# Multi-head cross-attention on one Trainium2 core: side work moved to later steps, the first key mask from a row of key sums, constant rows written by three engines

## The chip, the core and the metric

The kernel runs on one NeuronCore of a Trainium2 chip. TensorE (PE in the profile), VectorE (DVE), ScalarE (ACT), GpSimd (POOL) and SyncE (SP) each run their own instruction list in order and wait for one another by semaphores. DMAs are issued from the lists of SP, ACT and POOL. The metric is the device time in microseconds of one execution; lower is better. Three plain runs of the kernel before took 420.29, 420.64 and 420.75 us.

## The reference

Eight batches, 512 queries and 512 keys each, width 256, 16 heads of 16.

```python
Q = relu(queries @ Wq.T + bq); K = relu(keys @ Wk.T + bk); V = relu(values @ Wv.T + bv)
scores = einsum('bhqd,bhkd->bhqk', Qh, Kh) / sqrt(dh)
key_mask = sign(abs(keys.sum(-1)))
scores = where(key_mask[:, None, None, :] == 0.0, NEG, scores)   # NEG = -2**32 + 1
scores = where(causal == 0.0, NEG, scores)                       # lower triangle stays
attn = softmax(scores) * sign(abs(queries.sum(-1)))[:, None, :, None]
out = (attn @ Vh, heads side by side) + queries
return gamma * (out - mean) / (std(ddof=1) + EPS) + beta
```

Here `keys` and `values` are the same array `ctx_1024`, and `queries` is `x`. All in float32.

## The kernel before, in words

**Stages and steps.** The main loop has stages t = 0 to 8 of 20 steps m each. In stage t the scores of batch t are made query-wise (`ps_s`, PE L933), and VectorE takes their maxima over blocks of keys (`step_max`, L725). Sixteen steps later (LAG) the same scores are made again key-wise (`scores_t`, `ps_t`, PE L957), ScalarE takes their exponential (L565), and PE multiplies them with the values (L988). So in stage t the steps 0 to 15 still work on batch t - 1. `causal` (L965) adds the triangle to both score banks.

**Side work.** After each step PE may do one job from the table `SIDE`: the projections K, Q (two halves) and V (four tiles) of batch t + 1, `KM` (the row of masked keys), `VS` (the sum of all values), `M` (the transposed maxima, two halves) and `O` (the transposed output of a group of four heads). They share one PSUM bank, `ps_side`. Through `held` a job waits until the one before it has been read out. ScalarE reads K, Q, V, M, KM and VS (`evacuate`, after the exponential and any `high` or `input_high` of that step), VectorE reads O.

**Stacks.** The score products contract over a stack of up to 55 rows: constant rows that pick a query tile (`fixed`, written by `fix_rows`), the mask row, three parts of the split-precision projections (`stack_half`, six DMAs for one half), and the maxima (`stack_maxima`, two DMAs). Step 0 and step 10 of a stage wait for both stacks, the mask and the constant rows of their half; `scores_t` waits for the maxima in steps 16 and 6. Two stacks are used in turn; the constant rows are written once into each.

**Splits.** K and Q of batches 1 to 7 are products of split operands: ScalarE makes `in_high` (`IN_STEPS`: K in step 3, Q in step 8), GpSimd `in_low` (L447). Job K0 waits for all of `in_low_K` and, once, for `w_low`; job Q0 for all of `in_low_Q`.

**GpSimd's list in stage t:** `low("Q", t, 1)`, `residual(t-2, 3)`, `input_low("K")`, `addend(t-1)`, `residual(t-1, 0)`, `input_low("Q")`, `residual(t-1, 1)`, `low("K", ., 0)`, `low("Q", ., 0)`, `value_sum` (add the bias, clip, add four tiles), `residual(t-1, 2)`, `low("K", ., 1)`, `values` (times the key mask into `v_op`), and, in stages 2 to 6, `leave(t-2)`: gamma, beta and the output DMA. VectorE's `normalise` begins in step 3 of stage t with batch t - 2 and waits for all four `residual` of it.

**Before the loop** ScalarE writes the constant rows of Q into stack 0 and VectorE those of K; ScalarE writes those of stack 1 in steps 5, 7, 8 and 9 of stage 0 (`FIX_STEPS`). The mask of batch 0 goes V, `key_masks`, `KM`, ScalarE, four DMAs of SP.

Of the kernel before, what the change touches and what calls it, by code (L numbers as in the profile page):

```python
# [132 lines left out]
def xattn(nc, xT, ctxT, x, wqT, wkT, wvT, bq, bk, bv, gamma, beta, out):  # L133
    with ExitStack() as ctx:
# [120 lines left out]
        N_CONST = 7  # L255
# [2 lines left out]
        LOW, V_OP = 2, NT + 1
# [35 lines left out]

# [771 lines left out]
```

## Time and profile before

| what | value |
|---|---|
| three plain runs, median | 420.64 us |
| the profiled execution | 424.02 us |
| its span, first to last instruction | 422.1 us |
| mean granted TensorE clock | 0.939 of full |
| busy: PE, DVE, ACT, POOL | 367.4, 315.4, 290.5, 287.1 us |

The profile comes from one execution of its own. Its busy times tell how much an engine did, not that it was the bound; for that the waits inside a stage are read. "Granted clock" is the share of TensorE's full 2.4 GHz that it was given; its low level, 0.50, is 1.2 GHz.

### The profile page before, as it was taken

Reading aid. Unit: us, or ns where it says so; the run is one execution under the profiler, and the core shown is the slowest. Engines: PE = TensorE matmul, PEld = TensorE weight load, DVE = VectorE, ACT = ScalarE, POOL = GpSimd, SP = SyncE. Lnnn points to the kernel's source line nnn. Section 1 sums busy time; section 2 is a strip of 40 time slices with the busy share of each in tenths; the row PEclk is TensorE's granted clock in tenths of the full one; section 3 lists DMA queues with packets and bytes.
Section 4 is the critical chain, followed back from the end, with each engine's and each line's share of the span. In section 5 each row is a group of like instructions: output and inputs, shape, how many; then the busy total and the mean of one; then the engine's idle time right before and its main releaser. Section 6 shows DMA issues by size and latency. Waiting matters only on the chain.

```text
span 422.1 us, 10177 instructions
## 1 busy us (share of the span) xinstructions
PE 367.4 (87%) x3860; PEld 221.3 (52%) x3860; DVE 315.4 (75%) x636; ACT 290.5 (69%) x374; POOL 287.1 (68%) x431
## 2 busy tenths in 40 slices
PE   8668599999999999899989998999989987887850
PEld 7345366656565655556555565566555544443420
DVE  4545477676789886988698877877698859887836
ACT  5278948777777776778767875777777864577641
POOL 6785358666857598839984898659983995105860
PEclk9955689999999999999999998999999997999995
DMA  5685045233522345133514253233513232000111
GB/s 187 139 220 156 0 155 179 79 100 130 177 79 86 121 137 171 51 114 115 181 54 128 82 179 126 72 134 128 180 50 104 68 126 68 2 2 5 51 50 51
DMA packets 28768, 44.70 MB, mean 106 GB/s; under 512 B 4496, under 2 KB 11280, under 8 KB 28720
## 3 DMA queue, kind: packets, MB, share of 16 engines
q1 hardware_dynamic: 26096, 39.07, 28.7%
q0 software_dynamic: 1328, 3.81, 3.2%
q10 hardware_dynamic: 1296, 1.18, 1.0%
q8 instruction: 30, 0.49, 0.5%
q14 instruction: 18, 0.15, 0.1%
HBM read 13.76 MB, written 4.19 MB: 43 GB/s over the span
## 4 chain that ended last, share of the span: by engine, by line
PE 34%; POOL 24%; DVE 19%; ACT 11%; issue 8%; SPq 2%; DMA 1%; POOLq 0%; DVEq 0%; ACTq 0%
DVE block_max L725 9%; PE ps_o L988 8%; PE ps_s L933 6%; PE ps_side L895 5%; PE ps_t L957 4%; POOL v_raw L458 4%; ACT probs L565 4%; POOL y L506 3%; POOL y L503 3%; POOL v_raw L455 3%; PE ps_side L878 3%; POOL v_op L472 3%; ACT stack_Q L639 2%; PE ps_s L965 2%; PE ps_side L912 2%
## 5 line engine op out<-in xcount | busy, mean ns | idle before, releaser
L725 DVE TENSOR_REDUCE block_max<-ps_s 128x8 f32<-128x1024 f32 x160 | 194.4, 1219 | 49.1 <-PE ps_s L965 47.7
L565 ACT ACTIVATE probs<-ps_t 128x1024 f32<-128x1024 f32 x150 | 153.4, 1023 | 75.0 <-PE ps_t L965 73.7
L988 PE MATMUL ps_o<-probs,v_op 128*32 128x512 f32 (+3 forms) x1024 | 89.7, 445 | 5.5 <-ACT probs L565 5.5
L933 PE MATMUL ps_s<-stack_K,stack_Q 53*128 53x384 f32 (+3 forms) x512 | 85.3, 393 | 8.3 <-DMA stack_Q<-parts_q 5.4
L933 PEld LDWEIGHTS ps_s<-stack_K,stack_Q 53*128 53x128 f32 x512 | 43.9, 199 | 67.4 <-issue 53.7
L957 PE MATMUL ps_t<-stack_Q,stack_K 55*128 55x384 f32 (+2 forms) x480 | 66.3, 334 | 7.0 <-ACT probs L565 6.9
L496 POOL TENSOR_TENSOR acc<-acc,base 128x256 f32<-128x256 f32 x31 | 22.7, 731 | 42.1 <-DVE acc L768 41.0
L957 PEld LDWEIGHTS ps_t<-stack_Q,stack_K 55*128 55x128 f32 x480 | 41.1, 189 | 14.9 <-ACT probs L565 13.3
L965 PE MATMUL ps_s<-triangle,select 64*128 64x128 bf16 (+1 forms) x680 | 47.4, 219 | 0.0
L439 POOL TENSOR_TENSOR parts_q<-proj_q,parts_q 128x256 fp32r<-128x256 f32 x30 | 21.2, 729 | 26.4 <-ACT parts_q L594 26.3
L965 PE MATMUL ps_t<-triangle,select 64*128 64x128 bf16 (+1 forms) x600 | 38.6, 207 | 0.0
L988 PEld LDWEIGHTS ps_o<-probs,v_op 128*32 128x32 f32 x1024 | 23.5, 108 | 26.7 <-issue 16.6
L878 PE MATMUL ps_side<-wv_sb,ctxT_sb 128*128 128x257 f32 x112 | 35.4, 443 | 1.2 <-ACT v_sum L620 0.9
L965 PEld LDWEIGHTS ps_s<-triangle,select 64*128 64x128 bf16 x680 | 20.8, 100 | 18.6 <-issue 13.0
L458 POOL TENSOR_SCALAR v_raw<-v_raw 128x256 f32<-128x256 f32 x32 | 28.0, 900 | 3.3 <-DVE no_key L718 2.7
L447 POOL TENSOR_TENSOR in_low_K<-ctxT_sb,in_high_K 128x256 fp32r<-128x256 f32 x28 | 19.5, 724 | 8.7 <-ACT in_high_K L586 8.7
L439 POOL TENSOR_TENSOR parts_k<-proj_k,parts_k 128x256 fp32r<-128x256 f32 x28 | 20.0, 735 | 6.5 <-ACT parts_k L594 6.5
L447 POOL TENSOR_TENSOR in_low_Q<-xT_sb,in_high_Q 128x256 fp32r<-128x256 f32 x28 | 19.7, 735 | 6.6 <-ACT in_high_Q L586 6.5
L878 PEld LDWEIGHTS ps_side<-wv_sb,ctxT_sb 128*128 128x128 f32 x112 | 21.0, 208 | 6.1 <-ACT v_sum L620 1.1
L490 POOL TENSOR_TENSOR base<-base,x_sb 128x256 f32<-128x256 f32 x32 | 22.5, 732 | 0.6
L572 ACT ACTIVATE oT<-ps_o,least_denom 128x512 f32<-128x512 f32 x32 | 21.8, 682 | 1.4 <-PE ps_o L988 1.4
L792 DVE BATCH_NORM_STATS2 stats<-acc 128x6 f32<-128x256 f32 x32 | 11.8, 415 | 14.6 <-POOL acc L496 14.5
(135 smaller groups left out, 613.5 us busy)
## 6 DMA issues: line engine op xcount, KB each, us to landing
stack_K<-parts_k SPq DMA_DIRECT2D x96, 128.0 KB, 2.8
stack_Q<-parts_q SPq DMA_DIRECT2D x92, 128.0 KB, 2.7
ctxT_sb<-in_ctxT SPq DMA_DIRECT2D x8, 512.0 KB, 3.5
xT_sb<-in_xT SPq DMA_DIRECT2D x8, 512.0 KB, 4.2
x_sb<-in_x SPq DMA_DIRECT2D x8, 512.0 KB, 3.5
out<-y POOLq DMA_DIRECT2D x7, 512.0 KB, 4.9
stack_Q<-parts_q ACTq DMA_DIRECT2D x4, 128.0 KB, 5.1
stack_K<-no_key_row SPq DMA_DIRECT2D x32, 8.0 KB
```

The costliest lines, as they stand in the source:

```text
L439: g.tensor_tensor(parts[o][:, 1, c], proj[o][:, c], parts[o][:, 0, c].bitcast(F32), ALU.subtract)\
L447: g.tensor_tensor(low_of[o][:, c, h], in_sb[o][:, c, h], high_of[o][:, c, h].bitcast(F32), ALU.subtract)\
L458: steps.add(g.tensor_scalar(v_raw[:, q, 0:D], v_raw[:, q, 0:D], 0.0, None, ALU.max))
L490: g.tensor_tensor(base[:, q, :], base[:, q, :], x_sb[b % 2][:, q, :], ALU.add).then_inc(base_ready, 1)
L496: g.tensor_tensor(acc[b % 2][:, :, cols], acc[b % 2][:, :, cols], base[:, :, cols], ALU.add)\
L565: nc.scalar.activation(probs[:, slot:slot + 2, :], t_banks(b, j)[:], ACT.Exp, scale=SCALE).then_inc(p_ready, 1)
L725: v.tensor_reduce(dst, ps_s[n % 2][:].rearrange("p b (c k) -> p b c k", k=P), AX.X, ALU.max)\
L878: last = mm(bank[:, 0:D + 1], ctxT_sb[:, c, i * P:(i + 1) * P], wv_sb[:, c, :], start=(c == 0), stop=(c == KC - 1))
L933: mm(banks[:, s, c:c + w], q_s[rows, pair, tile * P:(tile + 1) * P], k_s[rows, pair, 0:w], start=(k == 0), stop=False, skip_group_check=True)
L957: mm(banks[:, s, c:c + w], k_s[rows, pair, tile * P:(tile + 1) * P], q_s[rows, pair, S - w:S], start=(k == 0), stop=False, skip_group_chec ...
L965: last = mm(diagonals(banks[:, s, :], columns, e), select[rows, e, :], triangle[rows, side, :].unsqueeze(1).to_broadcast([SUB, len(columns ...
L988: last = mm(ps_o[r * VC:(r + 1) * VC, S - w:S], v_op[b % 2][:, tile, 4 * group + r, :], probs[:, slot, c:c + w], start=(tile == 0), stop=( ...
```

## The change

- The table: M of the second half goes from step 1 to 3, VS from 6 to 18, M of the first half from 11 to 13. The last stage has a table of its own, `SIDE_END`, with M in step 1.
- `key_mask` is gone. A value whose key is masked isn't zeroed any more; the mask row alone takes its weight. GpSimd clips straight from `v_raw` into `v_op` (whose column of ones is written once), and `value_sum` reads `v_op`.
- The first mask comes from two products of a column of ones with `ctxT_sb` (`KEY_SUMS`, in a bank of `ps_t`); VectorE makes `no_key_row` from it (`first_mask`), and GpSimd issues its four DMAs.
- Constant rows: ScalarE writes one band of the first half of Q, VectorE the other and all of K of stack 0; GpSimd writes the second half of Q in stack 0 and all of stack 1. `least_denom` is made later on VectorE.
- GpSimd's list: `leave(t-3)` stands behind `input_low("K")`, in stages 3 to 7; `values` stands ahead of `low("K", ., 1)`, and `value_sum` last. Blanking `v_op`, `values(0)` and `value_sum(0)` stand behind `low("Q", 0, 1)`.

```diff
-SIDE = {0: ("O", 3), 1: ("M", 1), 2: ("V", 0), 4: ("V", 1), 5: ("O", 0), 6: ("VS", 0), 7: ("V", 2), 9: ("K", 0),
-        10: ("O", 1), 11: ("M", 0), 12: ("Q", 0), 14: ("V", 3), 15: ("O", 2), 16: ("KM", 0), 17: ("K", 1), 19: ("Q", 1)}
+SIDE = {0: ("O", 3), 2: ("V", 0), 3: ("M", 1), 4: ("V", 1), 5: ("O", 0), 7: ("V", 2), 9: ("K", 0), 10: ("O", 1),
+        12: ("Q", 0), 13: ("M", 0), 14: ("V", 3), 15: ("O", 2), 16: ("KM", 0), 17: ("K", 1), 18: ("VS", 0), 19: ("Q", 1)}
+SIDE_END = {0: ("O", 3), 1: ("M", 1), 5: ("O", 0), 10: ("O", 1), 15: ("O", 2), 18: ("O", 3)}
-FIX_STEPS = {5: ("K", 1, 0), 7: ("Q", 1, 0), 8: ("K", 1, 1), 9: ("Q", 1, 1)}
...
 # SP, before the loop
-            stack_mask(0, 0)
-            stack_mask(0, 1)
...
 # GpSimd, after the constants
-            pool.wait_ge(const_ready, N_CONST)
+            stack_mask(pool, 0, 0)
+            stack_mask(pool, 0, 1)
             pool.wait_ge(ones_ready, 1)
             max_ones(pool, 0)
...
             def value_sum(b):
+                clipped = v_op[b % 2][:, :, :, 0:DH]
+                pool.wait_ge(v_op_ready, V_OP * (b + 1))
...
+            def pool_rows(o, i, hf):
+                fix_rows(g.tensor_copy, o, i, hf)
+                pool.wait_ge(fixed_in[o][i][hf], 2)
...
             def values(b):
                 if b >= 2:
                     pool.wait_ge(pv_done, (b - 1) * GROUPS * PV_STEPS)
                 for q in range(NT):
-                    g.tensor_tensor(v_op[b % 2][:, q, :, 0:DH], v_raw[:, q, 0:D].rearrange("p (h d) -> p h d", d=DH),
-                                    key_mask[:, q:q + 1].unsqueeze(2).to_broadcast([P, H, DH]), ALU.mult)\
-                        .then_inc(v_op_ready, 1)
-                g.tensor_copy(v_op[b % 2][:, :, :, DH:DH + 1],
-                              key_mask[:].unsqueeze(2).unsqueeze(3).to_broadcast([P, NT, H, 1])
-                              ).then_inc(v_op_ready, 1)
+                    g.tensor_scalar(v_op[b % 2][:, q, :, 0:DH], v_raw[:, q, 0:D].rearrange("p (h d) -> p h d", d=DH),
+                                    0.0, None, ALU.max).then_inc(v_op_ready, 1)
+            def blank_values(i):
+                steps.done(g.memset(v_op[i][:], 0.0))
+                steps.done(g.memset(v_op[i][:, :, :, DH:DH + 1], 1.0))
...
+            pool.wait_ge(const_ready, N_CONST)
+            pool_rows("Q", 0, 1)
+            low("Q", 0, 1)
+            blank_values(0)
+            pool.wait_ge(read["V"], NT)
+            values(0)
             value_sum(0)
-            steps.done(g.memset(v_op[0][:], 0.0))
-            low("Q", 0, 1)
-            values(0)
             max_ones(pool, 1)
             for o in "KQ":
                 ... w_low ...
-            steps.done(g.memset(v_op[1][:], 0.0))
+            pool.wait_ge(w_low_ready, 2)
+            for o in "KQ":
+                pool_rows(o, 1, 0)
+            blank_values(1)
             for t in range(B):
                 b = t + 1
...
                 if b < B:
                     input_low("K", b)
+                if t >= 3:
+                    leave(t - 3)
                 if t >= 1:
                     addend(t - 1)
                     residual(t - 1, 0)
...
                 if b < B:
                     low("K", b, 0)
                     low("Q", b, 0)
-                    value_sum(b)
+                    add_bias(b)
                 if t >= 1:
                     residual(t - 1, 2)
                 if b < B:
+                    steps.wait()
+                    if t == 0:
+                        for o in "KQ":
+                            pool_rows(o, 1, 1)
+                    values(b)
                     low("K", b, 1)
-                    values(b)
-                if 2 <= t < B - 1:
-                    leave(t - 2)
+                    value_sum(b)
...
 # ScalarE, before the loop
-            fix_rows(put, "Q", 0, 0)
+            fix_rows(put, "Q", 0, 0, (0,))
...
-            act.wait_ge(const_ready, N_CONST)
-            evacuate(("KM", 0), 0)
...
-            fix_rows(put, "Q", 0, 1)
+            act.wait_ge(denom_ready, 1)
...
 # VectorE, before the loop
             dve.wait_ge(fixed_ready, 1)
             fix_rows(v.tensor_copy, "K", 0, 0)
+            dve.wait_ge(fixed_ready, 2)
+            fix_rows(v.tensor_copy, "Q", 0, 0, (1,))
...
+            def first_mask():
+                dve.wait_ge(made["KM"], 1)
+                v.tensor_scalar(no_key_row[:], KEY_SUMS, 0.0, NO_KEY, ALU.is_equal, ALU.mult).then_inc(read["KM"], 1)
...
 # TensorE, before the loop
             project(0)
+            for c in range(KC):
+                last = mm(KEY_SUMS, ones[:, 0:1], ctxT_sb[:, c, :], start=(c == 0), stop=(c == KC - 1))
+            last.then_inc(made["KM"], 1)
             pe.wait_ge(const_dve, 2)
             for i in range(NT):
                 side(("V", i), 0)
-            pe.wait_ge(const_ready, N_CONST)
-            side(("KM", 0), 0)
+            pe.wait_ge(read["KM"], 1)
             project(1)
+            pe.wait_ge(const_ready, N_CONST)
```

## Rows read from the trace of the kernel before

**Rows 1.** Windows by stage: length; busy (count) PE, PEld, DVE, ACT, POOL; clock, DMA

```profile
111.41:155.12 43.71, 42.83 (x485) 26.04 (x481) 37.80 (x76) 33.68 (x46) 29.72 (x46) 1.00 0.33 112
155.12:200.70 45.58, 42.81 (x485) 25.98 (x481) 37.77 (x76) 33.91 (x46) 36.03 (x55) 1.00 0.37 118
...
246.25:292.88 46.63, 44.64 (x484) 26.92 (x480) 36.75 (x75) 33.79 (x46) 36.05 (x55) 0.96 0.36 116
```

**Rows 2.** List of waits, whole run: who <- whom, us in total, times, longest

```profile
DVE stats L792 <- POOL acc L496: 14.5, 6, 3.0
```

**Rows 3.** Timeline, POOL, end of stage 2: start, us, operation, idle before and releaser

```profile
156.48 2.80 POOL L503 TENSOR_TENSOR y<-y,gamma_sb 128x256 f32<-128x256 f32 x4
...
163.34 1.41 POOL L439 TENSOR_TENSOR parts_q<-proj_q,parts_q 128x256 fp32r<-128x256 f32 x2
```

**Rows 4.** Timeline, PE, step 6 of stage 5

```profile
261.14 0.89 PE L904 MATMUL ps_side<-v_sum_in,ones 128*128 128x256 f32 x2 [1.07 <-DVE acc L768]
```

**Rows 5.** Timeline, PE, stage 2: VS, M0 and the start of Q0

```profile
124.73 0.70 PE L904 MATMUL ps_side<-v_sum_in,ones 128*128 128x256 f32 x2
...
136.10 0.30 PE L907 MATMUL ps_side<-ident,max_parts 128*64 128x128 f32 x1 [0.40 <-DVE acc L768]
...
137.13 0.50 PE L895 MATMUL ps_side<-in_high_Q,w_high_Q 128*128 128x512 f32 x1
```

**Rows 6.** Slices of the page: granted clock in tenths, 40 equal slices

```profile
PEclk9955689999999999999999998999999997999995
```

**Rows 7.** Timeline, POOL, stage 2

```profile
119.99 2.79 POOL L447 TENSOR_TENSOR in_low_K<-ctxT_sb,in_high_K 128x256 fp32r<-128x256 f32 x4 [4.69 <-ACT in_high_K L586]
123.92 0.24 POOL L482 TENSOR_SCALAR uniform<-factor 128x4 f32<-128x4 f32 x1 [1.13 <-DVE factor L765]
...
130.38 2.82 POOL L447 TENSOR_TENSOR in_low_Q<-xT_sb,in_high_Q 128x256 fp32r<-128x256 f32 x4
```

**Rows 8.** Timeline, ACT, step 3 of stage 2

```profile
118.87 1.05 ACT L586 ACTIVATE in_high_K<-ctxT_sb 128x1024 fp32r<-128x1024 f32 x1
```

**Rows 9.** Timeline, POOL, prologue and stage 0

```profile
20.11 1.23 POOL L463 TENSOR_TENSOR v_sum_in<-v_raw 128x256 f32<-128x256 f32 x2
...
22.07 1.80 POOL L511 MEMSET v_op<- 128x2048 f32 x1
...
26.78 2.31 POOL L472 TENSOR_TENSOR v_op<-v_raw,key_mask 128x256 f32<-128x256 f32 x4
...
34.98 2.77 POOL L447 TENSOR_TENSOR in_low_K<-ctxT_sb,in_high_K 128x256 fp32r<-128x256 f32 x4
...
61.82 3.29 POOL L458 TENSOR_SCALAR v_raw<-v_raw 128x256 f32<-128x256 f32 x4
```

**Rows 10.** Timeline, PE, stage 0: first scores, K0, M0 and V3

```profile
24.43 0.80 PE L933 MATMUL ps_s<-stack_K,stack_Q 53*128 53x512 f32 x2 [5.38 <-DMA stack_Q<-parts_q]
...
42.10 0.79 PE L895 MATMUL ps_side<-in_high_K,w_high_K 128*128 128x512 f32 x1 [0.31 <-ACT v_raw L607]
...
51.34 0.42 PE L907 MATMUL ps_side<-ident,max_parts 128*64 128x128 f32 x1 [4.69 <-ACT proj_k L581]
...
56.97 1.14 PE L878 MATMUL ps_side<-wv_sb,ctxT_sb 128*128 128x257 f32 x4
```

**Rows 11.** Timeline, ACT, prologue

```profile
6.00 3.84 ACT L639 ACTIVATE stack_Q<-fixed_q 5x2048 fp32r<-5x2048 f32 x2 [1.05 <-POOL fixed_q L409]
```

**Rows 12.** Timelines of DVE and POOL, prologue

```profile
6.51 2.45 DVE L285 CAST stack_K<-fixed_k 4x2048 fp32r<-4x2048 f32 x2
...
7.88 1.18 POOL L421 COPY select<-select 64x64 bf16<-64x64 bf16 x1
...
9.87 0.23 POOL L421 COPY select<-select 64x64 bf16<-64x64 bf16 x1
```

**Rows 13.** Groups of instructions, POOL, shapes apart: count, busy us, mean ns, idle

```profile
L475 POOL COPY v_op<-key_mask 128x64 f32<-128x64 f32 x8 | 2.4, 299 | 0.0
...
L414 POOL CAST ident_b<-ident 128x128 bf16<-128x128 f32 x1 | 0.3, 289 | 0.1
```

More of the change, by code:

```diff
@@ L215, in xattn @@
         ones_in = [sem(f"ones_in{i}") for i in range(2)]
-        fixed_in = [[sem(f"fixed_in{i}{hf}") for hf in range(HALVES)] for i in range(2)]
+        fixed_in = {o: [[sem(f"fixed_in_{o}{i}{hf}") for hf in range(HALVES)] for i in range(2)] for o in "KQ"}
+        denom_ready = sem("denom_ready")
         ctx_in = sem("ctx_in")
@@ L235, in xattn @@
         mask_in = [sem(f"mask_in{i}") for i in range(2)]
+        first_mask_in = [sem(f"first_mask_in{i}") for i in range(2)]
         v_clipped = sem("v_clipped")
@@ L253, in xattn @@
         pool_steps = sem("pool_steps")
[L255 removed]
+        N_CONST = 6
         N_W = 2 * 16
         N_BLANK = 5
[L258 removed]
+        LOW, V_OP = 2, NT
         WARM = 14
@@ L279, in transposed, with fix_rows @@
             return (b, j) if 0 <= b < B else (None, j)
-        def fix_rows(put, o, i, hf):
+        def fix_rows(put, o, i, hf, subs=(0, 1)):
             rows = fixed[o].shape[0]
-            for s in range(2):
+            for s in subs:
                 put(stack[o][i][s * SUB:s * SUB + rows, hf * 4:hf * 4 + 4, :],
-                    fixed[o][:].unsqueeze(1).to_broadcast([rows, PAIRS // 2, S])).then_inc(fixed_in[i][hf], 1)
+                    fixed[o][:].unsqueeze(1).to_broadcast([rows, PAIRS // 2, S])).then_inc(fixed_in[o][i][hf], 1)
         def max_ones(eng, i):
@@ L293, in max_ones, with stack_mask @@
                               ones[0:PARTS, :].unsqueeze(1).to_broadcast([PARTS, PAIRS * NT, P])).then_inc(ones_in[i], 16)
+        def stack_mask(eng, b, hf):
+            eng.wait_ge(read["KM"], nth("KM", b))
+            if b >= 2:
+                eng.wait_ge(t_full, (b - 2) * STEPS + (hf + 1) * STEPS // 2)
+            for s in range(2):
+                row = s * SUB + MASK_ROW
+                eng.dma_start(stack["K"][b % 2][row:row + 1, hf * 4:hf * 4 + 4, :].bitcast(F32),
+                              no_key_row[:].unsqueeze(1).to_broadcast([1, PAIRS // 2, S])
+                              ).then_inc(mask_in[hf] if b > 0 else first_mask_in[hf], 16)
         def stack_half(eng, o, b, hf, chosen=(0, 1)):
@@ L450, in value_sum @@
             def value_sum(b):
-                pool.wait_ge(read["V"], nth("V", b, NT - 1))
-                pool.wait_ge(mask_ready, 2 * (b + 1))
-                if b >= 1:
-                    for q in range(NT):
-                        steps.add(g.tensor_tensor(v_raw[:, q, 0:D], v_raw[:, q, 0:D], bv_sb[:, 0:D], ALU.add))
-                    steps.wait()
-                for q in range(NT):
-                    steps.add(g.tensor_scalar(v_raw[:, q, 0:D], v_raw[:, q, 0:D], 0.0, None, ALU.max))
-                steps.wait()
+                clipped = v_op[b % 2][:, :, :, 0:DH]
+                pool.wait_ge(v_op_ready, V_OP * (b + 1))
                 if b >= 1:
@@ L466, in value_sum, with add_bias @@
                     .then_inc(v_sum_ready, 1)
+            def pool_rows(o, i, hf):
+                fix_rows(g.tensor_copy, o, i, hf)
+                pool.wait_ge(fixed_in[o][i][hf], 2)
+            def add_bias(b):
+                pool.wait_ge(read["V"], nth("V", b, NT - 1))
+                pool.wait_ge(mask_ready, b)
+                for q in range(NT):
+                    steps.add(g.tensor_tensor(v_raw[:, q, 0:D], v_raw[:, q, 0:D], bv_sb[:, 0:D], ALU.add))
             def values(b):
@@ L824, in _ @@
                 add_bias(0, i)
-            key_masks(0)
             fix_rows(v.tensor_copy, "K", 0, 1)
+            dve.wait_ge(ident_ready, 1)
+            steps.done(v.tensor_reduce(least_denom[:], ident[:, DH::VC], AX.X, ALU.add))
+            v.tensor_scalar(least_denom[:], least_denom[:], TINY, None, ALU.mult).then_inc(denom_ready, 1)
             low("K", 0, 1)
```

54 lines of the change are left out of this document (23 added, 31 removed).

## Prediction

> **How I read it.** A batch's attention takes one stage t of 20 steps m. I read the page's slices first (is TensorE the bound, at which clock), then the windows cut at the first maximum of each stage, then, inside one undisturbed and one disturbed stage, the timelines of GpSimd (POOL), TensorE (PE) and ScalarE (ACT) beside each other, and last the prologue. All sums stand against the profiled execution, 424.02 us by its own clock with a span of 422.1; the three plain runs have the median 420.64, so a result R there is R x 420.64/424.02 here.
>
> **What bounds it now.** The stage table [rows 1] is the key. Stage 2 takes 43.71 us with PE busy 42.83; stage 3 takes 45.58 with the same PE work (42.81), and GpSimd busy 6.3 us more. PE sets the pace, and from stage 3 on something adds 1.9. The list of waits names it: VectorE's `stats` waits for GpSimd's `acc`, six times, up to 3.0 us, 14.5 in all [rows 2]. GpSimd reaches that `residual` late, because at the end of stages 2 to 6 `leave` stands in its queue: from 156.48 to the next operation at 163.34 is 6.86 us [rows 3]. VectorE is in order, so its next maximum, which PE needs, waits too. Stage 5 is 1.05 longer still (46.63 against 45.58) at a mean clock of 0.96 instead of 1.00 [rows 1]: after an idle 1.07 us ahead of the L904 product that product took 0.89 where it had taken 0.70 [rows 4, 5], so the clock had gone from 2.4 to 1.2 GHz. In the slices PEclk is 5 or 6 early in the run [rows 6]: batch 0 ran mostly at 1.2 GHz.
>
> **Part 1: `leave` moves from the end of a stage to behind `input_low("K")` of the next.** The wait of `stats` goes: what is late next? In stage 2, which has no `leave`, I follow GpSimd: `in_low_K` from 119.99 (2.79), `uniform` at 123.92 after 1.13 of waiting, `in_low_Q` at 130.38 for 2.82, so done at 133.20 [rows 7]. PE's projection Q0 (step 12), which needs all four `in_low_Q`, began at 137.13 [rows 5]: slack 3.9. Behind `leave` queue `addend`, `residual(t-1, 0)` and `input_low("Q")`. 6.86 of `leave`, less the 1.13 idle that it fills, shifts them by 5.7. M1 no longer stands in step 1, so all starts 0.25 sooner: `in_low_Q` ends at 133.20 + 5.7 - 0.25 = 138.65. PE in turn comes to Q0 sooner, because what stood ahead of it moved behind: VS 0.63 (its 0.70 less overlap), M0 0.23 and the 0.40 for which M0 waited for VectorE [rows 5], and later by 0.3 (part 2): 137.13 - 1.26 + 0.3 = 136.17. PE therefore waits 2.5 us at Q0 in stages 3 to 6. The cover of 3.9 us is overdrawn.
>
> **Part 2: the other moves in the schedule.** M1 now stands in step 3. ACT reads its result only behind the step's exponential and `in_high_K` (from 118.87 for 1.05 [rows 8]), so until about 119.9; V1 in step 4 waits for that read through `held` and could begin near 119.7: +0.3 in every stage. Its DMAs (2 from SP) have until step 6, over 3 us, enough. `stack_half` of Q behind them on SP moves by some 3 us towards step 10 and keeps about 3. M0 in step 13 saves the 0.40 and has two steps to land. Dropping `key_mask` takes two small operations from VectorE and from GpSimd the clip, 3.29, and the masking, 2.31, in exchange for one clip into `v_op` of about 3.3 [rows 9]. That shortens GpSimd at a stage's end, where after `leave` has gone it has slack: nothing. VS at 18 waits for nothing (v_sum_in is a stage old). VectorE's work hides under PE's 42.8.
>
> **Stages.** Stage 2: 43.71 - 0.4 + 0.3 = 43.6. Stages 3 to 6: 43.71 - 0.4 + 0.3 + 2.5 = 46.1 each, 184.4, against 45.58 + 45.55 + 46.63 + 45.55 = 183.3 (the 200.70 and 292.88 rows of that table, not shown, have 45.55): +1.1. Clock: of the four old stalls of about 1.4 us one was followed by 1.2 GHz; after the idle 4.69 ahead of L907 [rows 10] it fell too. 2.5 in one piece lies between; I take three of four stages, each at 1.05 (what stage 5 has over stage 3) to 1.6 (half as much again, as PE has less slack behind Q0 than at L904), 1.3 taken: +3.9, ends 0 and 6.4. Stage 7 has no projections and so no Q0: only the old wait goes, 3.0 [rows 2]: -3.0 (ends -2 and -4.5). Stages 1 and 2 together +0.2. Sum without batch 0: +2.2.
>
> **Part 3: prologue and batch 0.** ACT's copies of `fixed_q` for the first half were two, 3.84 [rows 11]; one goes to VectorE, so ACT is free 1.9 sooner and the first products come at most 1.5 sooner than 24.43 [rows 10] (their inputs are the bound then). But VectorE's copies now start while GpSimd still makes `fixed_q`. The same GpSimd COPY of 64 columns took 1.18 beside VectorE's copies and 0.23 after them [rows 12]: GpSimd stood still for a VectorE copy. One such block (1.2 less what was left to run) leaves about 0.8 of the 1.5. The Trainium skill says the same in "SBUF — State Buffer", Who interferes with whom: a VectorE copy in a 2-port mode takes the port pair that it shares with GpSimd for the whole instruction; the trace agrees by the 1.18 against 0.23, and without that rule the sum would be 0.7 us lower. The first mask now comes from key sums (two 512-column products, about 1.9 on PE, in the hole in which it waited for `no_key`), and its four DMAs cost GpSimd about 3 us ahead of `fixed` copies that wait anyway.
>
> The gate is K0 of batch 1 in step 9. It needs `w_low` and `in_low_K`, which GpSimd had done by 34.98 + 2.77 = 37.75 [rows 9]; PE came at 42.10 [rows 10]. Ahead of it there now stand, after `low("Q", 0, 1)`: the blanking of `v_op`, 1.80, and the sum, 1.96 from 20.11 to 22.07, both of which used to be done before; a clip of 3.3 for 2.31 and the small COPY, 0.3 [rows 13]: +0.7; two strided memsets and their waits, 0.8; and four copies of 4 x 512 columns (K and Q, both bands). A copy's price isn't in the trace: the nearest rows are a CAST of 128 columns at 0.289, which with the COPY of 64 columns at 0.23 [rows 12] gives 0.9 ns a column, 2.0 us for 2048; and the strided COPY of 64 columns at 0.299 [rows 13], with the same fixed part 1.9 ns a column, 4.0 us. A memset of 2048 columns takes 1.80, so none is much cheaper. I take 2.0, since `fixed` is contiguous as in the CAST: 8.0 for four. In all 37.75 + 1.80 + 1.96 + 0.7 + 0.8 + 8.0 - 0.8 = 50.2. So PE starts K0 at 50.2 instead of 42.10. Not all of it is lost: PE used to wait until 51.34 behind ACT's copies of `fixed` (4.69 before L907 [rows 10]), and those are gone. From 50.2: K0 at 1.2 GHz 2.9, steps 10 to 12 at VectorE's pace 3.4, Q0 2.6, step 13 and M0 1.0, step 14 0.7: V3 begins at 60.8, where it began at 56.97 [rows 10]: +3.8; VS, then done, now follows: +0.6. Batch 0: +4.4; ends +1 (copies half as dear, or 2.4 GHz from 53 on) and +12 (4.0 a copy).
>
> The Trainium skill ("GPSIMD Engine Reference", Performance versus the Vector engine) gives about 1.8 cycles per element at 1.2 GHz as the best of its one-input loops, an estimate of 3.1 us a copy; the 512-column selects of this trace beat that, and no run here shows a copy of this size. By that price batch 0 would lose 4.4 more. It lies inside the bounds above.
>
> **Sum.** 424.02 + 2.2 + 4.4 = 430.6, which is 427.2 on the plain runs.
>
> **Rivals.** (a) Copies dear, 3 to 4 us each: +4 to +8, so 431 to 435. The strided row speaks for it (and the output is another type), the CAST against. (b) On the other side: `leave` doesn't delay Q0. If GpSimd reaches the end of `in_low_Q` at PE's time, stages 3 to 6 take 43.6: 4 x 2.5 + 3.9 = 13.9 less, 416.7, so 413.4. It decides once GpSimd's chain between `in_high_K` and Q0 is 2.5 us shorter than my sum, by an issue of the output DMA that overlaps (0.8 of the 6.86) and a PE that is itself late for other reasons. Against it: every link is a row of stage 2 or 3. (c) Cheap batch 0 and a clock that never falls: 430.6 - 3.9 - 3.4 = 423.3, so 419.9, no change. (d) The wait of `stats` stays, because another GpSimd operation holds `residual(t-2, 3)`: +2 in each of five stages, 437. Against: in stage 2, without `leave`, GpSimd idled 4.69 ahead of `in_low_K` [rows 7].
>
> **Chances.** Forecast 0.52 (own range 422 to 431), (a) 0.20, (b) 0.15, (c) 0.10, (d) 0.03. A difference under 0.2% can't be told from none. Faster takes (b) and half of (c): 0.20; within 0.2% 0.05; slower 0.75. The range 416 to 437 leaves out (b) and a little of (a) and (d).
>
> **What would show it.** Right: GpSimd's y operations after `in_low_K`; PE waiting ahead of the first product of Q0 (L895) for `in_low_Q` for about 2.5 us in stages 3 to 6, then half clock; `stats` without a wait; K0 of batch 1 released by GpSimd near 50; GpSimd's copies near 2.0. Wrong: no wait before Q0, stages of 43 to 44; copies of 1 or 4 us; K0 before 45.

## The result, and the profile after

The changed kernel takes 432.15 us in the median of four runs (431.16 to 432.57), against 420.69 for the kernel before on the same chip (420.29 to 424.16): a ratio of 1.025, 95% interval 1.0193 to 1.0307. It is slower, by 11.5 us. The forecast was 427.2 with a range of 416 to 437 and 0.75 on slower. The profiled execution took 431.87 us with a span of 430.1, against 422.1 before: 8.0 more.

First the windows cut at each stage's first maximum, as in [rows 1]: batch 0, then stages 1 to 7 (length; busy and count of PE, PEld, DVE, ACT, POOL; clock; DMA).

```profile
24.20:73.22 49.02, 31.27 (x235) 19.89 (x235) 26.90 (x38) 13.68 (x22) 42.61 (x44) 0.77 0.40 109
73.22:116.79 43.57, 42.72 (x480) 25.74 (x476) 30.62 (x47) 32.05 (x42) 30.96 (x46) 1.00 0.37 118
116.79:161.02 44.23, 43.39 (x484) 26.25 (x480) 37.50 (x74) 33.90 (x46) 27.51 (x41) 1.00 0.34 111
161.02:207.23 46.21, 43.42 (x484) 26.25 (x480) 38.64 (x74) 33.89 (x46) 33.81 (x50) 1.00 0.35 116
207.23:254.96 47.73, 44.95 (x484) 27.26 (x480) 38.60 (x74) 33.89 (x46) 33.52 (x49) 0.96 0.36 114
...
350.33:389.02 38.69, 32.59 (x426) 18.30 (x422) 33.86 (x64) 24.69 (x30) 16.50 (x25) 1.00 0.15 48
```

Stages 5 and 6, left out, take 47.69 and 47.68 at 0.96. Of the kernel before the same views gave, beside [rows 1], these windows for batch 0, stage 1 and stage 7:

```profile
25.40:68.43 43.03, 36.03 (x236) 22.68 (x236) 26.94 (x40) 32.55 (x32) 26.91 (x37) 0.68 0.45 131
68.43:111.41 42.98, 42.40 (x481) 25.77 (x477) 30.24 (x49) 31.83 (x42) 30.36 (x48) 1.00 0.36 121
...
338.44:380.62 42.18, 34.76 (x426) 19.21 (x422) 33.70 (x65) 24.41 (x30) 17.43 (x28) 0.92 0.14 46
```

The two tables give the budget of the 8.0:

| part | predicted | measured |
|---|---|---|
| up to the first maximum of stage 1 | +4.4 | 73.22 - 68.43 = +4.8 |
| stages 1 and 2 | +0.2 | 0.6 + 0.5 = +1.1 |
| stages 3 to 6, with the clock | +5.0 | 189.3 - 183.3 = +6.0 |
| stage 7 | -3.0 | 38.69 - 42.18 = -3.5 |
| behind the last maximum | 0 | 41.1 - 41.5 = -0.4 |
| sum | +6.6 | +8.0 |

The list of waits of the changed kernel has no row of `stats` behind `acc` any more [rows 2]. It has these instead:

```profile
PE ps_side L917 <- POOL in_low_K L450: 12.8, 1, 12.8
PE ps_side L917 <- POOL in_low_Q L450: 7.7, 4, 2.0
```

The first is K0 of batch 1, once; the second Q0 in stages 3 to 6, four times 1.9. GpSimd's timeline in stage 4, with `leave` behind `in_low_K`:

```profile
215.68 2.80 POOL L450 TENSOR_TENSOR in_low_K<-ctxT_sb,in_high_K 128x256 fp32r<-128x256 f32 x4 [4.52 <-ACT in_high_K L607]
218.45 2.79 POOL L513 TENSOR_TENSOR y<-y,gamma_sb 128x256 f32<-128x256 f32 x4
221.31 2.80 POOL L516 TENSOR_TENSOR y<-y,beta_sb 128x256 f32<-128x256 f32 x4
224.41 0.83 POOL L518 DMA_DIRECT2D out<-y  x1 [0.30 <-POOL y L516]
225.32 0.24 POOL L492 TENSOR_SCALAR uniform<-factor 128x4 f32<-128x4 f32 x1
...
231.69 2.79 POOL L450 TENSOR_TENSOR in_low_Q<-xT_sb,in_high_Q 128x256 fp32r<-128x256 f32 x4
```

There are 4.5 us of idle time ahead of `in_low_K` and none behind it, where TensorE waits for GpSimd's work: `in_low_Q` ends at 234.48. TensorE's timeline shows who was kept, and the clock:

```profile
234.62 0.56 PE L917 MATMUL ps_side<-in_high_Q,w_high_Q 128*128 128x512 f32 x1 [1.94 <-POOL in_low_Q L450]
234.98 0.63 PE L917 MATMUL ps_side<-in_low_Q,w_high_Q 128*128 128x512 f32 x1
```

A product of this form takes 0.40 at 2.4 GHz; behind the wait of 1.94 it takes 0.63, so the clock had gone to 1.2 GHz. That happened in stages 4, 5 and 6 and not in stage 3, after a wait of the same 1.95: 47.7 against 46.2, so 1.5 us a time. In batch 0, first TensorE's timeline at K0:

```profile
49.93 0.76 PE L917 MATMUL ps_side<-in_high_K,w_high_K 128*128 128x512 f32 x1 [12.76 <-POOL in_low_K L450]
```

and GpSimd's, with what stands ahead of the work that K0 waits for:

```profile
37.08 3.83 POOL L288 CAST stack_K<-fixed_k 4x2048 fp32r<-4x2048 f32 x2
40.97 3.83 POOL L288 CAST stack_Q<-fixed_q 5x2048 fp32r<-5x2048 f32 x2
44.86 1.80 POOL L486 MEMSET v_op<- 128x2048 f32 x1
47.01 2.77 POOL L450 TENSOR_TENSOR in_low_K<-ctxT_sb,in_high_K 128x256 fp32r<-128x256 f32 x4
```

K0 starts at 49.93 where 50.2 was forecast; a copy takes 3.83 / 2 = 1.9 us where 2.0 was taken.

### The profile page after: what moved, and what is told of

Same layout as the page of the kernel before. It is cut to its first block, busy times and chain, and to the rows that moved or that the text cites. A ratio compares the mean times of both kernels' runs of the same rounds, so it can differ in the third digit from the quotient of the medians.

```text
span 430.1 us, 10143 instructions
## 1 busy us (share of the span) xinstructions
PE 368.5 (86%) x3860; PEld 221.3 (51%) x3860; DVE 323.5 (75%) x629; ACT 270.5 (63%) x362; POOL 292.0 (68%) x407
## 4 chain that ended last, share of the span: by engine, by line
PE 46%; POOL 23%; issue 11%; ACT 9%; DVE 5%; DMA 4%; SPq 1%; ACTq 0%; POOLq 0%; DVEq 0%
PE ps_side L917 10%; PE ps_o L1014 10%; PE ps_s L959 7%; PE ps_t L983 6%; ACT probs L586 5%; POOL in_low_K L450 3%; PE ps_side L900 3%; POOL y L516 3%; POOL base L500 3%; PE ps_side L934 3%; POOL y L513 3%; POOL in_low_Q L450 3%; PE ps_s L991 2%; POOL base L495 2%; PE ps_t L991 2%
## 5 line engine op out<-in xcount | busy, mean ns | idle before, releaser
L1014 PE MATMUL ps_o<-probs,v_op 128*32 128x512 f32 (+3 forms) x1024 | 88.8, 441 | 5.5 <-ACT probs L586 5.5
L959 PE MATMUL ps_s<-stack_K,stack_Q 53*128 53x384 f32 (+3 forms) x512 | 82.9, 383 | 7.1 <-DVE block_max L743 3.6
L983 PE MATMUL ps_t<-stack_Q,stack_K 55*128 55x384 f32 (+2 forms) x480 | 67.6, 340 | 9.3 <-ACT probs L586 5.5
L959 PEld LDWEIGHTS ps_s<-stack_K,stack_Q 53*128 53x128 f32 x512 | 42.6, 193 | 55.1 <-issue 40.0
L991 PE MATMUL ps_s<-triangle,select 64*128 64x128 bf16 (+1 forms) x680 | 46.1, 215 | 0.0
L900 PE MATMUL ps_side<-wv_sb,ctxT_sb 128*128 128x257 f32 x112 | 32.8, 416 | 1.6 <-ACT v_raw L628 1.1
L481 POOL TENSOR_SCALAR v_op<-v_raw 128x256 f32<-128x256 f32 x32 | 26.4, 852 | 0.2
L917 PE MATMUL ps_side<-in_high_K,w_high_K 128*128 128x512 f32 x28 | 13.5, 482 | 15.2 <-POOL in_low_K L450 12.8
L602 ACT ACTIVATE proj_k<-ps_side,bk_sb 128x512 f32<-128x512 f32 x15 | 10.3, 689 | 23.7 <-PE ps_side L917 23.3
L474 POOL TENSOR_TENSOR v_raw<-v_raw,bv_sb 128x256 f32<-128x256 f32 x28 | 18.2, 685 | 7.2 <-DVE no_key L731 7.2
```

The source lines that it names most:

```text
L481: g.tensor_scalar(v_op[b % 2][:, q, :, 0:DH], v_raw[:, q, 0:D].rearrange("p (h d) -> p h d", d=DH), 0.0, None, ALU.max).then_inc(v_op_read ...
L900: last = mm(bank[:, 0:D + 1], ctxT_sb[:, c, i * P:(i + 1) * P], wv_sb[:, c, :], start=(c == 0), stop=(c == KC - 1))
L917: last = mm(bank, w[kind][:, c, cols], a[kind][:, c, :], start=(c == 0 and k == 0), stop=(c == KC - 1 and k == 2))
L959: mm(banks[:, s, c:c + w], q_s[rows, pair, tile * P:(tile + 1) * P], k_s[rows, pair, 0:w], start=(k == 0), stop=False, skip_group_check=True)
L983: mm(banks[:, s, c:c + w], k_s[rows, pair, tile * P:(tile + 1) * P], q_s[rows, pair, S - w:S], start=(k == 0), stop=False, skip_group_chec ...
L991: last = mm(diagonals(banks[:, s, :], columns, e), select[rows, e, :], triangle[rows, side, :].unsqueeze(1).to_broadcast([SUB, len(columns ...
```

## The experiments

All ratios are against the kernel before, run on the same chip in the same rounds (its medians there: 420.9 to 422.5 us). "m0" is the first maximum of stage 1, which is the end of what batch 0 costs.

### leave back at the stage's end (a1_leave_back)

```diff
-                if t >= 3:
-                    leave(t - 3)
...
+                if 2 <= t < B - 1:
+                    leave(t - 2)      # last in the stage, behind value_sum(b)
```

> The changed kernel with one edit undone: leave(t-2) at the end of stages 2 to 6 again. Theory (the place of leave makes the wait at Q0): that wait (four times 1.9 to 2.0 us) and the half clock after it go from stages 3 to 6, and the old wait of VectorE's stats for GpSimd's acc comes back, about 2 us in stages 3 to 7, so these stages take about 46.1 us instead of 46.2, 47.7, 47.7, 47.7, stage 7 some 3 us more: 429 to 431 in all, against 432.15. Rival (the wait at Q0 comes from the moved side work, not from leave): it stays, and the old wait is added: 436 or more.

Measured: 422.85 us, ratio 1.0028 (0.9982 to 1.0075). So the place of `leave` is worth 9.3 of the 432.15. The direction was right, the size not: the time lies 6 us below the 429 that the theory gave as its least, since I had expected the old wait of `stats` back at its old price. The window of stage 4:

```profile
204.26:248.71 44.45, 43.24 (x486) 26.26 (x483) 37.18 (x75) 33.89 (x46) 33.52 (x49) 1.00 0.35 122
```

and the row of `stats` in the list of waits:

```profile
DVE stats L810 <- POOL acc L506: 10.8, 6, 2.2
```

The wait is there, 1.8 each, but stages 3 to 6 take 44.5, only 0.3 over stage 2 (44.24). Before, six waits of 2.4 went with stages 1.9 over stage 2.

### A redundant clip added to that (d1_clip_back)

```diff
+                    for q in range(NT):
+                        steps.add(g.tensor_scalar(v_raw[:, q, 0:D], v_raw[:, q, 0:D], 0.0, None, ALU.max))
+                    steps.wait()
                     values(b)
```

> a1_leave_back (422.85; leave at the stage's end, stages 3 to 6 at 44.5) with a second, redundant clip of v_raw in place (four operations, 3.3 us) ahead of the one into v_op, which gives GpSimd at the stage's end about the work that it had before the change. Theory (leave at the end had become cheap because the change had taken a clip from the path in front of it): GpSimd's idle 2.16 ahead of low K(b, 1) is filled and leave and the residual behind it come 1.1 later, so stages 3 to 6 take 45.4 to 46, the wait of stats grows from 10.8 to 15 to 18 in all, time 427 to 430. Rival (it is cheap because of where M1 and VS now stand, not because of the length of the value path): stages stay within 0.3 of 44.5, 423 to 424.5.

Measured: 427.52, 1.0139 (1.0099 to 1.0179), stages 3 to 6 at 45.6 to 45.7. In the list of waits:

```profile
DVE stats L813 <- POOL acc L506: 16.3, 6, 3.2
```

The theory holds: 3.3 us more of GpSimd work ahead of `leave`, and the cheap place is dear again, +1.1 a stage for 0.9 more of wait. So the change had itself removed, by its shorter value path, most of what `leave` cost at the end of a stage; I had costed that shortening at nothing.

### Before, with leave alone moved (b1_leave_moved)

```diff
                     input_low("K", b)
+                if t >= 3:
+                    leave(t - 3)
                 if t >= 1:
                     addend(t - 1)
```

(and its call at the stage's end is gone)

> The kernel before with the one edit that moves leave behind input_low K of the next stage. Theory: stats no longer waits, Q0 waits for in_low_Q by 3.9 - 5.7 = 1.8 us in stages 3 to 6, half clock after most of these; stages of about 45.5 plus 1.5 where the clock falls, stage 7 shorter by 3: 419 to 423, no clear difference. Rival (the move alone is what slows the change): 425 or more. Other rival (the move alone is a gain, as the stats wait is worth 2 us a stage and nothing follows it): 410 to 412.

Measured: 422.32, 1.0027 (0.998 to 1.0073): no difference that can be told. The windows of stages 3, 5 and 7:

```profile
153.41:200.19 46.78, 44.13 (x484) 26.81 (x480) 39.13 (x75) 33.82 (x46) 36.12 (x55) 0.96 0.36 115
...
247.21:292.67 45.46, 42.87 (x484) 26.05 (x480) 39.12 (x75) 33.82 (x46) 36.09 (x55) 1.00 0.36 119
...
339.65:377.78 38.13, 32.15 (x426) 18.09 (x422) 34.06 (x64) 24.33 (x30) 17.56 (x28) 1.00 0.15 51
```

and the new row in the list of waits:

```profile
PE ps_side L895 <- POOL in_low_Q L447: 5.0, 4, 1.2
```

The wait of `stats` is swapped for one of Q0, 1.2 each, with one of 0.86 at M0 before it (TensorE's timeline of stage 5, at 272.40). A stage takes 45.46 at full clock, as before, and 46.8 to 47.0 in the three stages where 1.2 GHz followed; stage 7 gains 4.

### Before, with leave moved and the new order (b2_leave_table)

```diff
-SIDE = {0: ("O", 3), 1: ("M", 1), ..., 6: ("VS", 0), ..., 11: ("M", 0), ...}
+SIDE = {0: ("O", 3), ..., 3: ("M", 1), ..., 13: ("M", 0), ..., 18: ("VS", 0), ...}
+SIDE_END = {0: ("O", 3), 1: ("M", 1), 5: ("O", 0), 10: ("O", 1), 15: ("O", 2), 18: ("O", 3)}
```

> The kernel before with leave moved (b1, 422.3) and the new order of the side work, nothing else. Theory (the order costs 0.5 in every stage, and it brings TensorE to Q0 0.8 sooner, so that its wait for in_low_Q grows from 1.2 to about 2.0 and half clock follows it in all or three of the four stages): stages 1 and 2 +0.5 each, stages 3 to 6 at 47.6 where the clock falls, 425.5 to 428. With batch 0's +4.8 that is the changed kernel's 432. Rival (the 0.5 a stage belongs to the value path or the rows, and leave alone makes the stall): within 1 us of 422.3.

Measured: 428.1, 1.0152 (1.0095 to 1.0208), at the upper end of what I gave, with the changed kernel's own wait, 7.7 in four, and its stages: 43.59 and 44.17, then 47.72, 47.67, 46.13 and 47.59. Two of the change's parts give its whole loss in the stages.

### After, with the old order alone (f1_order_back)

```diff
-SIDE = {0: ("O", 3), ..., 3: ("M", 1), ..., 13: ("M", 0), ..., 18: ("VS", 0), ...}
+SIDE = {0: ("O", 3), 1: ("M", 1), ..., 6: ("VS", 0), ..., 11: ("M", 0), ...}
```

> The changed kernel with one part undone: the old order of the side work (M1 in step 1, VS in step 6, M0 in step 11) in the stages with a next batch; leave, the copies and all else as in the changed kernel. Theory (the order alone costs 0.6 in each of six stages, and 0.8 more at Q0 through an earlier TensorE): stages 1 and 2 at 43.0 and 43.7, the wait for in_low_Q falls from 1.9 to 1.2 each, half clock follows it still in two or three of four stages, 426 to 428. Rival (with the shorter value path the order hardly matters, and the wait of Q0 is leave's alone): stages 3 to 6 as in the changed kernel, 430 to 432. Second rival (a wait of 1.2 doesn't bring half clock here): stages 3 to 6 at 45.4 to 45.6, 422 to 424.

Measured: 424.17, 1.004 (1.0005 to 1.0075). Stages 1 and 2 at 42.97 and 43.70, Q0 waits 5.0 in four, stages 3 to 6 at 46.88, 47.00, 45.45, 46.98: the first theory, in every window. The time is below its 426 to 428, since the profiled execution was the slowest of ten (426.72; the others down to 420.79). The ends differ in the granted clock, 0.958 at 420.79 and 0.935 at 426.72, but not all between them does: 424.17 had 0.936 and 426.4 had 0.939.

### After, with the copies for stack 1 back on ScalarE (e1_rows_scalar)

```diff
-            for o in "KQ":
-                pool_rows(o, 1, 0)          # and the pair for half 1
...
+                    if t == 0 and m in FIX_STEPS:
+                        fix_rows(put, *FIX_STEPS[m])
```

> The changed kernel with one part undone: the four copies of fixed rows for the second stack are ScalarE's again (steps 5, 7, 8 and 9 of stage 0). Theory (these copies on GpSimd are what batch 0 lost): in_low_K starts near 39.5 instead of 47.01, K0 of batch 1 at 42 instead of 49.93, TensorE waits 3 to 5 us behind ScalarE's copies in the next steps as in the kernel before, and the first maximum of stage 1 comes at 68 to 70 instead of 73.2; the other stages and their stalls stay: 427 to 429. Rival (the loss is in the other edits of the prologue, the key sums and the fixed rows of the first stack): first maximum of stage 1 at 72 to 73, 431 to 432.

Measured: 427.35, 1.0156 (1.0083 to 1.023); m0 at 69.03, and from there on the stages of the changed kernel to 0.1. TensorE's timeline at K0 and Q0 of batch 1:

```profile
40.90 0.77 PE L915 MATMUL ps_side<-in_high_K,w_high_K 128*128 128x512 f32 x1 [1.84 <-POOL in_low_K L451]
...
49.92 0.80 PE L915 MATMUL ps_side<-in_high_Q,w_high_Q 128*128 128x512 f32 x1 [3.01 <-ACT proj_k L598]
```

Against the changed kernel's profile the four copies cost 73.22 - 69.03 = 4.2 us on GpSimd more than on ScalarE, though TensorE does wait for ScalarE's (3.01). But batch 0 varies from one execution to the next. a1 does the same work there as the changed kernel, and its window for batch 0 ends 1.3 sooner:

```profile
22.90:71.89 48.99, 33.28 (x237) 21.07 (x235) 26.90 (x39) 14.01 (x22) 42.71 (x44) 0.72 0.46 124
```

(d1's ends at 71.96). So the copies cost between 2.9 and 4.2 us. The rest of the new prologue and the value path together are worth nothing that shows: b2, without them, and this kernel have the same ratio to 0.001, each known to some 0.6%.

### After, with two of the copies later (a2_rows_late)

```diff
-                pool_rows(o, 1, 0)      # was ahead of blank_values(1)
+                if t == 0:              # now behind input_low("Q", 1)
+                    for o in "KQ":
+                        pool_rows(o, 1, 0)
```

> The changed kernel, with GpSimd's four copies for the first half of stack 1 moved behind in_low_Q of stage 0 (leave as in the changed kernel). Theory (the copies hold K0 of batch 1): in_low_K ends near 42 instead of 49.8, K0 starts there instead of 49.93, and stage 1 starts 5 to 7 us sooner: 425 to 427. Rival (the copies are covered, something else holds batch 0, the clock or the DMAs of the stacks): K0 sooner, but stage 1 starts within 2 us of before: 430 to 432.

Measured: 429.33, 1.0185 (1.0143 to 1.0227), between the two theories. K0 comes at 41.31, 8.6 sooner, but m0 at 70.19, only 3.0 sooner. TensorE waits further on, by its timeline:

```profile
57.58 0.80 PE L985 MATMUL ps_t<-stack_Q,stack_K 55*128 55x512 f32 x2 [5.64 <-DMA stack_Q<-max_rows]
```

and SP's queue shows behind what:

```profile
45.62 8.78 SPq L320 DMA_DIRECT2D stack_K<-parts_k  x6
54.44 1.45 SPq L356 DMA_DIRECT2D stack_Q<-max_rows  x2
```

The copies now stand ahead of `low("K", 1, 0)`, for which SP's six transfers of K wait, and the maxima's transfers are queued behind those.

### leave in two parts (a6_split)

```diff
+                if t >= 3:
+                    leave(t - 3)        # times gamma
                 if b < B:
                     input_low("K", b)
-                if t >= 3:
-                    leave(t - 3)
+                if t >= 3:
+                    leave_out(t - 3)    # plus beta, and the output DMA
```

(on top of the two later copies)

> The changed kernel with the copies late (as in the second run) and leave in two parts: gamma before in_low_K, where GpSimd idled 4.5 us, beta and the output DMA behind it. Theory: the chain ahead of in_low_Q grows by about 2.5 us only, under the slack of 3: no wait of stats, none at Q0, stages 3 to 6 at 44.3 as stage 2, no half clock: 12 us less than the changed kernel there and 6 in batch 0: 413 to 416. Rival (another bound takes over at once): 420 or more.

Measured: 417.2, 0.9892 (0.985 to 0.9933), above the 413 to 416 of the theory, but faster than both kernels. Stages 2 to 6 all take 44.16; the window of stage 4:

```profile
201.43:245.59 44.16, 43.32 (x484) 26.23 (x480) 36.92 (x74) 33.86 (x46) 33.69 (x50) 1.00 0.39 123
```

and GpSimd's timeline at its start:

```profile
205.31 2.79 POOL L513 TENSOR_TENSOR y<-y,gamma_sb 128x256 f32<-128x256 f32 x4
209.95 2.79 POOL L450 TENSOR_TENSOR in_low_K<-ctxT_sb,in_high_K 128x256 fp32r<-128x256 f32 x4 [1.84 <-ACT in_high_K L615]
212.70 2.78 POOL L518 TENSOR_TENSOR y<-y,beta_sb 128x256 f32<-128x256 f32 x4
```

Gamma fills the idle time ahead of `in_low_K`, so only the other half stands ahead of `in_low_Q`. GpSimd is as busy as in the changed kernel (33.7 against 33.5), the same PE products run, and neither wait is left, nor any clock loss behind batch 0.

### The old order on that (c1_old_table)

> The split version (a6_split, 417.2 us, stages 2 to 6 at 44.16) with the old order of the side work: M1 in step 1, VS in step 6, M0 in step 11. Theory (the new order itself costs: V1 waits for the read of M1, and the steps are fed less evenly): stages 1 to 6 fall by 0.45 to 0.55 each to 43.6 to 43.7, as in the kernel before; in all -3, 413.5 to 415. Rival (the 0.5 comes from the other edits that all these kernels share, such as GpSimd's two-part value path): stages stay at 44.2 and the time at 417. Second rival: M1 and VS early bring a stall of their own (VS in step 6 before GpSimd has the sum, or stats behind acc): stages 45, 420 to 422.

Measured (the diff is f1's): 411.95, 0.975 (0.9728 to 0.9771). Stage 2 takes 43.71, stages 3 to 6 43.58 each; stages 1 to 7 are shorter by 0.45 to 0.60 each, 3.9 in all. The time fell by 5.2, below the range that I gave; the span fell by 3.8 (413.7 to 409.9), as the stages say, and the rest is what a6's profiled run (415.4) lies below its median.

Why the order costs 0.6 shows in the maxima of steps 18 and 19 and in TensorE's step 18. VectorE's timeline in stage 2 of the kernel before:

```profile
150.77 1.22 DVE L725 TENSOR_REDUCE block_max<-ps_s 128x8 f32<-128x1024 f32 x1 [0.61 <-PE ps_s L965]
152.68 1.23 DVE L725 TENSOR_REDUCE block_max<-ps_s 128x8 f32<-128x1024 f32 x1 [0.68 <-PE ps_s L965]
```

of the changed kernel:

```profile
156.05 1.22 DVE L743 TENSOR_REDUCE block_max<-ps_s 128x8 f32<-128x1024 f32 x1 [0.61 <-PE ps_s L991]
158.59 1.23 DVE L743 TENSOR_REDUCE block_max<-ps_s 128x8 f32<-128x1024 f32 x1 [1.31 <-PE ps_s L991]
```

and TensorE's there:

```profile
157.05 0.70 PE L926 MATMUL ps_side<-v_sum_in,ones 128*128 128x256 f32 x2
157.68 0.51 PE L959 MATMUL ps_s<-stack_K,stack_Q 53*128 53x256 f32 x4
```

From one maximum to the next it was 152.68 - 150.77 = 1.91 us and is 158.59 - 156.05 = 2.54: the 0.63 that VS takes ahead of the scores stand bare on the path. Where VS came from it gave back less: from the maximum of step 5 to that of step 7 it is 4.59 us with VS (c1) and 4.29 without (a6). The whole difference sits at that one step. In stage 4, counted from its first maximum, the maximum of step 18 comes at 39.23 in a6 (240.66 - 201.43) and at 39.26 in c1 (239.14 - 199.88); that of step 19 comes at 41.76 and 41.16, and 0.6 is what is left at the stage's end. So up to step 18 the other moves take back the 0.30 that VS gave. No run moves VS alone.

### All four copies spread (c2_spread, c3_both, c4_spread_early)

On a6, c2 puts K's first half behind `in_low_Q`, Q's first half between the two `low` of batch 1, and the second half into stage 1; c3 is c2 with the old order. c4 is c3 with the last two placed anew:

```diff
                     values(b)
+                    if t == 0:
+                        pool_rows("K", 1, 1)
...
                 if t == 1:
-                    pool_rows("K", 1, 1)
+                    pool_rows("Q", 1, 1)     # behind low("Q", 1, 1)
...
-                if t == 1:
-                    pool_rows("Q", 1, 1)     # behind input_low("Q", 2)
```

> The split version with the four copies of fixed rows for the second stack spread: K's first half behind in_low_Q, Q's first half between the low parts of K and Q, K's second half at the start of stage 1, Q's second half behind in_low_Q of stage 1. Theory (what batch 0 still loses is GpSimd's queue order: low K of batch 1 stood behind four copies at 51.6, and SP's queue, with the maxima's transfers, behind it): low K begins near 47.8, the two waits of TensorE for the maxima's and Q's transfers (3.7 and 3.1) shrink by 3 to 5, the first maximum of stage 1 comes at 64.5 to 66.5 instead of 69.5; 412.5 to 414.5. Rival (the transfers themselves or ScalarE's part of batch 0 are the limit): 416 to 417.5. Second rival (Q's second half at stage 1 is too late for its step 10 or holds the residual): stage 1 longer by 1 to 3, 417 to 419.

Measured: 420.81, 0.9961 (0.9937 to 0.9985). m0 came at 67.20 (2.3 sooner than a6's 69.53), but stage 1 took 51.35. TensorE's timeline ahead of its step 10:

```profile
92.67 0.80 PE L972 MATMUL ps_s<-stack_K,stack_Q 53*128 53x512 f32 x2 [5.75 <-POOL stack_Q L288]
```

It is the second rival, at 7.8 us instead of 1 to 3: `addend` and its wait for `factor` stand ahead of Q's rows in GpSimd's list, so they came 5.75 late, and half clock followed (0.93 in that window).

> Both of the edits above on the split version: old order of the side work and the copies spread. If their gains lie in different places (every stage, batch 0) they add: -3 and -4 from 417.2, so 409.5 to 411.5 (0.973 to 0.978 of before). If one eats the other (with VS and M0 early, GpSimd's sum or the maxima's transfers of stage 1 are late): 412 to 415.

Measured: 414.04, 0.9804 (0.9777 to 0.9832): the same loss in stage 1 (50.12), the gain of the order intact, m0 at 65.04.

> c3_both (414.04) with the last two copies placed anew: K's second half behind the values of stage 0 (GpSimd idled 2.26 there), Q's second half at the start of stage 1, ahead of in_low_K. c3 gained 4.6 up to the first maximum of stage 1 and lost 7 in stage 1, where TensorE's step 10 waited 5.6 for Q's rows; theory: that wait goes and the gain stays, stage 1 at 43 to 44, first maximum of stage 1 at 65 to 66.5, 406.5 to 409 (0.965 to 0.970 of before). Rival (the copy ahead of low K(1, 1) delays K's second half and with it the sum and low Q(1, 1), so that stage 1's start or its step 10 gives it back): 410 to 412, no better than c1.

Measured: 407.23, 0.9651 (0.9607 to 0.9695), the fastest of all: m0 at 65.74, stage 1 at 42.95, stages 3 to 6 at 43.6. The window of stage 6:

```profile
283.08:326.64 43.56, 42.89 (x486) 26.17 (x482) 37.40 (x75) 33.67 (x46) 33.69 (x50) 1.00 0.33 112
```

## Why the prediction was right or wrong

**The sign and the mechanism** held: `leave` behind `in_low_K` overdraws the cover of Q0, the wait of `stats` goes, half clock follows three of four such waits, and the copies hold K0 of batch 1. a1 and b1 show the first, e1 the last.

**Q0's wait** was put at 2.5 and is 1.94. GpSimd's side is as summed: in stage 4 it is 225.32 - 218.45 = 6.87 from the start of `leave` to `uniform`, for 6.86, and `in_low_Q` ended 27.25 us after the stage's first maximum, for 138.65 - 111.41 = 27.24. TensorE's side isn't: it was ready for Q0 after 234.62 - 1.94 - 207.23 = 25.45, where my sum has 136.17 - 111.41 = 24.76. I had it come 1.26 - 0.3 = 0.96 sooner than before, and it came 0.27 sooner; of the 0.63 taken off for VS, step 6 gave back 0.30.

**The order** is the step that failed. I had it give 0.4 and cost 0.3 (stage 2: 43.6), took "VS at 18 waits for nothing" to mean that it costs nothing there, and treated TensorE's jobs as the same work in another place. Measured: 44.23, and c1, b2 and f1 agree on 0.5 to 0.6 a stage. VS cost 0.30 in step 6 and costs 0.63 in step 18, where the next maximum waits for TensorE. Over stages 1 to 7 of a6 and c1 the order is worth 3.9 us. TensorE's wait for `in_low_Q` also grows, from 5.0 to 7.7 us in four (b1 to b2), but much of that only changes its place: under the old order M0 waited 0.86 just before. The stages at full clock differ by 0.67 there (45.46 and 46.13), not by 0.5 and 0.7 together. The +0.2 for stages 1 and 2 didn't follow from my own terms either: 43.6 for stage 2 is 0.1 less than before.

**The clock** was 3 times 1.3, measured 3 times 1.5: 0.6 short. The two misses on either side, a shorter wait (0.6 in each of four stages) and a longer stage, nearly cancel in stages 3 to 6: +5.0 against +6.0.

**Stage 7** gained 3.5 for 3.0. **Batch 0** lost 4.8 for 4.4. V3 started at 58.74, not at 60.8, since TensorE was back at 2.4 GHz there. From V3 to the end of the window it then took 14.5 us, where it had taken 11.5 and I had added only the 0.6 of VS. TensorE's timeline shows a wait for the maxima's transfers and 1.2 GHz in K1 behind it:

```profile
61.83 0.51 PE L983 MATMUL ps_t<-stack_Q,stack_K 55*128 55x512 f32 x2 [1.14 <-DMA stack_Q<-max_rows]
...
64.80 0.63 PE L917 MATMUL ps_side<-in_low_K,w_high_K 128*128 128x512 f32 x1
```

That 4.4 and 4.8 lie so close is in part luck. Kernels with the old prologue reach this point at 66.74 to 68.43 (b1, b2, before), those with the new one and the new order at 71.89 to 73.22 (a1, d1, the changed kernel; f1, with the old order, at 70.91), so the loss is anything from 3.5 to 6.5. Rival (a), dear copies, falls with 1.9 us each.

**The step to the plain runs** cost more than any term of the sum: I took 424.02 as 3.4 us too high throughout and scaled it down. It was one of the slower executions of a kernel whose span goes from 417.9 at a mean clock of 0.961 to 422.5 at 0.939 and, once, 423.6 at 0.943. So the 3.4 probably lie where its clock was low: batch 0 (which ended at 68.43, and in b1 and b2, the same there, at 66.74 and 68.12), stage 5 at 0.96, stage 7 at 0.92. No trace of a faster execution of it is there to show that. The changed kernel's profiled run (431.87) had nothing of the sort to take off: against plain runs its loss is 11.5, against the profiles 8.0. Of the 5.0 us by which 432.15 lies over 427.2, 1.4 are the sum's and the other 3.6 this.

**Rival (b)**, slack found at Q0, did not occur; the way to its time exists, though: a6 shows that `leave` can pass without delaying anything, if it is cut in two.

**Shown and not shown.** By ratio (each known to some 0.5%), moving `leave` costs 0.3%, which can't be told from none, the new order on top 1.2%, the rest of the prologue and the value path nothing, the copies on GpSimd 0.9%, which is hardly more than the two intervals allow and is shown rather by K0 and by the window of batch 0. Undone singly, `leave` gives 2.2%, the order 2.1%, the copies 0.9%: more than the whole 2.5%, as each of the first two removes part of the same stalls. That VS in step 18 is what the order costs is read from the traces of a6 and c1, not from a run with VS alone. Why the clock falls in three stages of four and not in all stays open.

## What to carry to other kernels

Before moving a block of work on an in-order engine, list its idle gaps and the deadline behind each: a block of 7 us that fits no gap whole may fit two in halves. A job moved on the bounding engine isn't free because its total stays: look for the steps in which that engine waits for another, and leave the job there: VS cost half as much in step 6 as in step 18. Where the profiled execution lies apart from the plain runs, find the stages in which it lies apart, ahead of scaling anything.

## What the runs showed of the hardware

A VectorE CAST holds up GpSimd, and GpSimd's copies hold up VectorE. GpSimd's timeline in the prologue of the changed kernel:

```profile
4.63 0.60 POOL L409 TENSOR_SCALAR_AFFINE_SELECT fixed_q<-fixed_q 5x512 f32<-5x512 f32 x1
5.38 1.40 POOL L411 TENSOR_SCALAR_AFFINE_SELECT fixed_q<-fixed_q 5x512 f32<-5x512 f32 x1
...
18.27 5.02 POOL L288 CAST stack_Q<-fixed_q 5x2048 fp32r<-5x2048 f32 x2
```

and VectorE's:

```profile
4.70 3.16 DVE L288 CAST stack_K<-fixed_k 4x2048 fp32r<-4x2048 f32 x2 [1.94 <-POOL fixed_k L407]
...
16.77 2.48 DVE L288 CAST stack_K<-fixed_k 4x2048 fp32r<-4x2048 f32 x2
...
19.79 1.75 DVE L717 TENSOR_TENSOR parts_k<-proj_k,parts_k 128x512 fp32r<-128x512 f32 x1 [0.17 <-ACT parts_k L615]
```

The same select of 512 columns takes 0.60 where it starts first, 0.07 ahead of the cast, and 1.40 where it meets the cast that runs from 4.70; GpSimd's pair of copies takes 5.02 beside one and 3.83 elsewhere. The reverse I had not looked for: VectorE's subtraction of 512 columns took 1.75 beside GpSimd's copies and 0.72 elsewhere. The Trainium skill, "SBUF — State Buffer", Who interferes with whom, has both: the two engines share a port pair, and a VectorE cast in a 2-port mode, or an operation with two SBUF inputs, contends for it with a GpSimd instruction that reads SBUF. These rows agree, with 0.8 and 1.2 us on GpSimd and 1.0 on VectorE.

A wait of about 1.9 us on TensorE was followed by 1.2 GHz in three stages of four, and so was one of 1.2 (b1, f1). The fall cost 1.3 to 1.6 us in nearly every such stage, about as much as the wait, but 2.8 in stage 3 of a2 (48.89 against 46.13 at full clock), where after a wait of the same 1.95 it lasted longer.
